# The last batch's split of x written where the shared expert reads it, in a layer of a gated scan and a mixture of experts

### What is the reference?

```
# scan part: d = sigmoid(decay)
projected = xn @ W_in.T
state[s]  = d * state[s-1] + (1 - d) * projected[s]     # along the 512 rows of a batch
attn      = states @ W_out.T + bias
# expert part: 32 experts of width 352, top 6 of each token, and a shared expert of width 704
scores = softmax(xn @ wg_router.T);  w, idx = top_k(scores, 6);  w = w / sum(w)
y      = sum over the 6 choices of  w * ((silu(xn @ w_gate[e]) * (xn @ w_up[e])) @ w_down[e])
shared = (silu(xn @ ws_gate) * (xn @ ws_up)) @ ws_down
out    = x + attn + y + shared
```

### What was edited?

The shared expert takes the batches in the order 3, 0, 1, 2 (`BATCH`). The split of batch 3 that `in_proj(3)` reads is written into `xT_hi[0]`, `xT_lo[0]` (`xb_of`), and the first units of the shared expert read it there; the second split of batch 0 by ScalarE and GpSimd is gone, and batch 0 is split in unit 0, in the buffer and at the place where batch 1 was. `xb_hi(3)` waits for `s_bst0` where it waited for `in_proj(2)`. Counts of `s_xt` and `s_xth` fall by one, TensorE's first two units wait for no `s_xt`, and the tiles of `out` are loaded and stored in the new order.

```diff
--- before.py
+++ after.py
@@ -63,6 +63,8 @@
 
 SH = 2 * B
 UNITS = SH + E
+BATCH = (B - 1,) + tuple(range(B - 1))
+TURNED = B - 1
 
 
 def rank_of(u):
@@ -97,6 +99,11 @@
 
 def column(u, t):
     return blocks_before(u) + t
+
+
+def shared_tile(t):
+
+    return TPB * BATCH[t // TPB] + t % TPB
 
 
 def weight_set(u):
@@ -347,6 +354,9 @@
                 return w_nar[:, s].rearrange("p c (h j f) -> p h c j f", h=2, j=2)[:, i]
             return w[:, s, W_DOWN:W_ALL]
 
+        def xb_of(b):
+            return xb if b < B - 1 else (xT_hi[0], xT_lo[0])
+
         def x_tile(t):
             return first4[:, t, :] if t < 4 else xring[:, t % 4, :]
 
@@ -455,17 +465,17 @@
             for i in range(4):
                 sp.wait_ge(s_bst[i], 16 * BASES)
             for t in range(4):
-                load_tile(t, tile_rows(out, t))
+                load_tile(t, tile_rows(out, shared_tile(t)))
 
             def store_shared(t):
                 sp.wait_ge(s_ysh, t + 1)
-                sp.dma_start(tile_rows(out, t), y_sb[t % 4]).then_inc(s_sst[t % 4], 16)
+                sp.dma_start(tile_rows(out, shared_tile(t)), y_sb[t % 4]).then_inc(s_sst[t % 4], 16)
 
             sp.wait_ge(s_order, 1)
             rank_set(0, SPLITS)
             for t in range(TPB):
                 store_shared(t)
-                load_tile(t % 4, tile_rows(out, t + 4))
+                load_tile(t % 4, tile_rows(out, shared_tile(t + 4)))
             for t in range(TPB, TILES):
                 if t == 2 * TPB:
                     sp.wait_ge(s_slots, TOPK)
@@ -552,8 +562,6 @@
             def low(dst, src, hi):
                 return g.tensor_tensor(dst, src, hi.bitcast(F32), ALU.subtract)
 
-            pool.wait_ge(s_xth, 1)
-            low(xT_lo[0][:], xnT[:, 0], xT_hi[0][:]).then_inc(s_xt, 1)
             for j in (GATE, UP):
                 pool.wait_ge(s_wh, j + 1)
                 low(split_part(w_lo, 0, j), raw_part(0, j), split_part(w_hi, 0, j)).then_inc(s_w0, 1)
@@ -619,12 +627,12 @@
             pool.wait_ge(s_zero, 32)
             for i in range(4):
                 pool.wait_ge(s_xns[i], 16 * TILES // 4)
-            pool.wait_ge(s_xt, B)
+            pool.wait_ge(s_xt, TURNED)
             gather(SH)
             gather(SH + 1)
             for u in range(SH, UNITS):
                 if u + 2 < UNITS:
-                    pool.wait_ge(s_xt, B + blocks_before(u + 1))
+                    pool.wait_ge(s_xt, TURNED + blocks_before(u + 1))
                     gather(u + 2)
                 if u == SH + 1:
                     for i in range(4):
@@ -646,7 +654,7 @@
                     g.tensor_copy(sidx[:], ids[:, bass.ds(col, 1)]).then_inc(s_gi, 1)
                     g.tensor_copy(swt[:], wts[:, bass.ds(col, 1)]).then_inc(s_gi, 1)
                     wait(s_gi, 3 * k + 3)
-                    wait(s_xt, k + B + XB_ALL)
+                    wait(s_xt, k + TURNED + XB_ALL)
                     pool.indirect_dma_start(
                         out=xe[:, 0, :], out_offset=None, in_=xn_rows[:, :],
                         in_offset=bass.IndirectOffsetOnAxis(ap=gidx[:], axis=0),
@@ -696,16 +704,13 @@
                                  ACT.Identity, scale=rstd[:, t:t + 1], bias=nmr[:, t:t + 1]
                                  ).then_inc(s_xn, 1)
 
-            def xg_hi(b):
-
-                act.wait_ge(s_xnT, TPB * (b + 1))
-                if b == 0:
-                    act.wait_ge(s_bst0, 64)
-                elif b == 1:
+            def xg_hi(i):
+
+                if i == 1:
                     act.wait_ge(s_st, DC * B)
                 else:
-                    act.wait_ge(s_ud, 6 * (b - 1))
-                copy(xT_hi[b % 2][:], xnT[:, b]).then_inc(s_xth, 1)
+                    act.wait_ge(s_ud, 6 * (i - 1))
+                copy(xT_hi[i % 2][:], xnT[:, BATCH[i]]).then_inc(s_xth, 1)
 
             def silu(q):
                 if q == 0:
@@ -747,10 +752,12 @@
 
             def xb_hi(b):
                 act.wait_ge(s_xnT, TPB * (b + 1))
-                if b >= 1:
+                if b == B - 1:
+                    act.wait_ge(s_bst0, 64)
+                elif b >= 1:
                     act.wait_ge(s_in, DC * b)
                 for c in range(DC):
-                    copy(xb[0][:, c, :], xnT[:, b, c, :]).then_inc(s_xbh, 1)
+                    copy(xb_of(b)[0][:, c, :], xnT[:, b, c, :]).then_inc(s_xbh, 1)
 
             def q(b, chunks=range(DC)):
                 for m in chunks:
@@ -798,7 +805,6 @@
             st_hi(1)
             q(2)
             xb_hi(3)
-            xg_hi(0)
             st_hi(2)
             q(3)
             act.wait_ge(s_in, DC * B)
@@ -979,7 +985,7 @@
                         if m == 0 and b == 0:
                             pe.wait_ge(s_wT, c + 1)
                         mm = three(p_gu[m % 2][:], [w[:, c, m::DC] for w in w_inT],
-                                   [v[:, c, :] for v in xb], c == 0, c == DC - 1)
+                                   [v[:, c, :] for v in xb_of(b)], c == 0, c == DC - 1)
                     mm.then_inc(s_in, 1)
                     if tiles and m == 0:
                         w_T(1, 2 * b)
@@ -1069,8 +1075,8 @@
                     gate_up_last(u)
                     return
                 q, n = 3 * u + c, tokens(u)
-                if c == 0:
-                    pe.wait_ge(s_xt, u // 2 + 1 if u < SH else B + blocks_before(u + 1))
+                if c == 0 and u >= 2:
+                    pe.wait_ge(s_xt, u // 2 if u < SH else TURNED + blocks_before(u + 1))
                 for j, pos, done in ((0, 2 * q, s_gd), (1, 2 * q + 1, s_ud)):
                     if c == 0 and u == 0:
                         pe.wait_ge(s_w0, j + 1)
@@ -1164,11 +1170,11 @@
             with pe.If(more > 0):
                 with pe.Fori(0, more) as k:
                     pe.wait_ge(s_xgn, k + 1)
-                    pe.wait_ge(s_xt, k + B + XB_ALL)
+                    pe.wait_ge(s_xt, k + TURNED + XB_ALL)
                     for c in range(DC):
                         last = t_.transpose(p_tx[:, c * P:(c + 1) * P], xe[:, 1, c::DC], ident[:])
                     last.then_inc(s_tx, 1)
-                    pe.wait_ge(s_xt, k + B + XB_ALL + 1)
+                    pe.wait_ge(s_xt, k + TURNED + XB_ALL + 1)
                     pe.wait_ge(s_w, SPLITS * k + SPLITS * (E + 2) + SPLITS)
                     for c in range(FC):
                         qk = 3 * k + 3 * UNITS + c
@@ -1453,9 +1459,9 @@
                     low(hT_lo[0:k, q % 2, 0:n], h_sb[0:k, 0:n], hT_hi[0:k, q % 2, 0:n]
                         ).then_inc(s_ht, 1)
 
-            def xg_lo(b):
-                dve.wait_ge(s_xth, b + 1)
-                low(xT_lo[b % 2][:], xnT[:, b], xT_hi[b % 2][:]).then_inc(s_xt, 1)
+            def xg_lo(i):
+                dve.wait_ge(s_xth, i)
+                low(xT_lo[i % 2][:], xnT[:, BATCH[i]], xT_hi[i % 2][:]).then_inc(s_xt, 1)
 
             def w_lo_T(i, c):
                 dve.wait_ge(s_wth, DC * i + c + 1)
@@ -1465,7 +1471,7 @@
             def xb_lo(b):
                 for c in range(DC):
                     dve.wait_ge(s_xbh, DC * b + c + 1)
-                    low(xb[1][:, c, :], xnT[:, b, c, :], xb[0][:, c, :]).then_inc(s_xb, 1)
+                    low(xb_of(b)[1][:, c, :], xnT[:, b, c, :], xb_of(b)[0][:, c, :]).then_inc(s_xb, 1)
 
             def scans(b, parts=()):
                 for m in range(DC):
@@ -1577,7 +1583,7 @@
                 i = blocks_before(u) + t
                 n = block_rows(u, t)
                 at_ = slice(t * P, t * P + n)
-                dve.wait_ge(s_xth, B + i + 1)
+                dve.wait_ge(s_xth, TURNED + i + 1)
                 low(xT_lo[u % 2][:, :, at_], xT_raw[u % 2][:, :, at_], xT_hi[u % 2][:, :, at_]
                     ).then_inc(s_xt, 1)
 
@@ -1685,7 +1691,7 @@
                         dve.wait_ge(s_wh, SPLITS * k + SPLITS * (E + 2) + j + 1)
                         low(split_part(w_lo, 0, j), raw_part(0, j), split_part(w_hi, 0, j)
                             ).then_inc(s_w, 1)
-                    dve.wait_ge(s_xth, k + B + XB_ALL + 1)
+                    dve.wait_ge(s_xth, k + TURNED + XB_ALL + 1)
                     low(xT_lo[0][:, :, 0:P], p_tx[:].rearrange("p (c t) -> p c t", c=DC),
                         xT_hi[0][:, :, 0:P]).then_inc(s_xt, 1)
                     for c in range(FC):
```

### What does the profiler show before the change?

How to read it: one execution, slowest core, us unless ns; L and a number is a source line. 1 busy time by engine, 2 the same in 40 slices (tenths; PEclk the granted TensorE clock), 3 DMA queues, 4 the chain that set the end, 5 groups by cost and what they waited for, 6 DMA issues and landing times.

```text
span 974.6 us, 14045 instructions
## 1 busy us (share of the span) xinstructions
PE 931.4 (96%) x4596; PEld 836.7 (86%) x4596; DVE 651.6 (67%) x1098; ACT 498.3 (51%) x853; POOL 516.9 (53%) x376
## 2 busy tenths in 40 slices
PE   6899979999999999999999999999999999999992
PEld 6798868888888888899999999999999899989891
DVE  6789987454533676877667766776677667667650
ACT  5543224222222355766566756676566566566641
POOL 6210257777740435656665666566547547546341
PEclk9899989999999999999999999999999999999996
DMA  9506236130232559999998998989999989999842
GB/s 331 165 1 218 87 110 206 38 88 1 87 97 90 145 192 295 252 226 217 227 247 244 227 233 216 285 214 221 246 258 239 252 245 249 255 246 245 207 55 37
DMA packets 125834, 182.59 MB, mean 187 GB/s; under 512 B 19012, under 2 KB 72900, under 8 KB 125760
## 3 DMA queue, kind: packets, MB, share of 16 engines
q1 hardware_dynamic: 97840, 126.14, 41.7%
q0 software_dynamic: 26704, 55.01, 28.1%
q10 hardware_dynamic: 1216, 0.53, 0.2%
HBM read 114.21 MB, written 40.85 MB: 159 GB/s over the span
## 4 chain that ended last, share of the span: by engine, by line
PE 55%; DMA 11%; DVE 10%; SPq 8%; issue 7%; POOL 5%; ACT 3%; ACTq 1%; POOLq 0%; DVEq 0%
PE p_gu L961 10%; PE p_gu L962 10%; PE p_gu L963 10%; SPq L369 8%; DMA xnT<-xn_rows,ids 7%; PE p_y L961 6%; PE p_y L962 6%; PE p_y L963 6%; DMA xnT<-xnT 3%; POOL xnT L599 3%; POOL out L613 2%; DVE w_lo L1214 2%; PE p_gu L1045 2%; PE p_gu L1043 2%; DVE scan L1475 1%
## 5 line engine op out<-in xcount | busy, mean ns | idle before, releaser
L613 POOL DMA_INDIRECT out<-rows,ids x112 | 204.0, 1822 | 221.4 <-ACT rows L672 197.0
L961 PE MATMUL p_gu<-xT_hi,w_hi 128*128 128x512 f32 (+12 forms) x800 | 280.5, 351 | 0.6 <-DVE xT_lo L1214 0.6
L963 PE MATMUL p_gu<-xT_hi,w_lo 128*128 128x512 f32 (+12 forms) x800 | 280.4, 351 | 0.0
L962 PE MATMUL p_gu<-xT_lo,w_hi 128*128 128x512 f32 (+12 forms) x800 | 280.3, 350 | 0.0
L599 POOL DMA_INDIRECT xnT<-xn_rows,ids x112 | 164.5, 1468 | 88.6 <-issue 33.3
L1214 DVE TENSOR_TENSOR w_lo<-raw,w_hi 128x1024 fp32r<-128x1024 f32 (+2 forms) x134 | 161.3, 1205 | 0.5 <-ACT w_hi L672 0.5
L961 PEld LDWEIGHTS p_gu<-xT_hi,w_hi 128*128 128x128 f32 x800 | 150.2, 188 | 12.0 <-DVE xT_lo L1214 1.0
L962 PEld LDWEIGHTS p_gu<-xT_lo,w_hi 128*128 128x128 f32 x800 | 150.3, 188 | 10.9
L963 PEld LDWEIGHTS p_gu<-xT_hi,w_lo 128*128 128x128 f32 x800 | 150.3, 188 | 7.2
L961 PE MATMUL p_y<-w_hi,hT_hi 128*128 128x512 f32 (+1 forms) x384 | 151.5, 395 | 4.9 <-DVE hT_lo L1214 2.0
L962 PE MATMUL p_y<-w_lo,hT_hi 128*128 128x512 f32 (+1 forms) x384 | 150.5, 392 | 0.0
(11 more groups left out here) (190 smaller groups left out, 1218.4 us busy)
## 6 DMA issues: line engine op xcount, KB each, us to landing
raw<-L_ffn_w_gate SPq DMA_DIRECT2D x32, 704.0 KB, 5.8
raw<-L_ffn_w_up SPq DMA_DIRECT2D x32, 704.0 KB, 7.8
xnT<-xnT SPq DMA_DIRECT2D x424, 48.0 KB
raw<-L_ffn_w_down SPq DMA_DIRECT2D x32, 512.0 KB
out<-rows SPq DMA_DIRECT2D x28, 256.0 KB, 3.3
xring<-L_attn_x SPq DMA_DIRECT2D x24, 256.0 KB, 3.6
raw<-L_ffn_w_down SPq DMA_DIRECT2D x32, 192.0 KB
xnT<-xnT SPq DMA_DIRECT2D x80, 64.0 KB
```

The source lines that it names most:

```text
L613: pool.indirect_dma_start(out=out[:, :], in_=y_sb[t][0:n, :], in_offset=None, out_offset=bass.IndirectOffsetOnAxis(ap=ids[0:n, col:col + 1 ...
L961: t_.matmul(dst, stat[0], mov[0], start=first, stop=False)
L962: t_.matmul(dst, stat[0], mov[1], start=False, stop=False)
L963: return t_.matmul(dst, stat[1], mov[0], start=False, stop=last)
```

### What were the times without the change?

| | |
|---|---|
| median of 3 runs | 976.37 us (974.53 to 980.57) |
| the profiled execution | 976.6 us, of which its span (first to last instruction) 974.6 us |
| TensorE busy (matmuls) | 931.4 us, 96% of the span |
| VectorE busy | 651.6 us, 67% |
| ScalarE busy | 498.3 us, 51% |
| GpSimd busy | 516.9 us, 53% |
| mean granted TensorE clock | 0.985 of full speed |

### What happened to the run time?

Run time went down by 0.56%.

The changed kernel takes 971.31 us (median of 20 runs, 968.37 to 976.45), the kernel before 976.29 us (20 runs, 972.83 to 981.19). The ratio is 0.9944, with a 95% interval of 0.9930 to 0.9959: 5.5 us faster, with 4.0 to 6.8 inside the interval. The forecast was 971.8.

What follows compares the result with a forecast made beforehand. VectorE's queue was taken to bound the end of phase 1; 4.40 us of stall removed plus 0.2 us of clock gave 4.6 us, so 976.4 - 4.6 = 971.8 us, range 968.5 to 975.0 us.

Steps and rivals of the forecast that it cites:

- the 4.40 us of GpSimd's stall: VectorE's xb_lo(3), end of phase 1: 6.89 us falls to 2.49 without GpSimd's subtraction, and all 4.40 us reach TensorE.
- clock 0.2: TensorE's tile 11 of out_proj: clock still falls, loss 1.7 us instead of 1.87, so 0.2 us gained.
- base of tile 8: VectorE addition that frees the accumulator for TensorE's tile 11: moves from 132.34 to 127.9 us.
- rival A: Clock stays up during TensorE's 2.82 us wait before tile 11: 6.3 us gained, 970.1 us; chance 0.35.
- TensorE's wait: Idle time before tile 11 of out_proj: falls from 6.15 to 2.82 us, so VectorE stays the bound.
- The idle time of 1.07 us at 104.47: TensorE's wait for a base addition in out_proj: vanishes, so out_proj(1) and in_proj(3) end 1.07 us earlier.
- The stall of the moved subtractions: GpSimd's two weight subtractions, moved to 119.46 us, stall VectorE's slot steps and fourth scan 4.28 us, same as before.
- ScalarE's copy: Removed xg_hi(0), 1.91 us, followed by 9.40 us of idleness: lies in idle time, costed at nothing.
- C: Stall of xb_lo(3) not GpSimd's doing, or it meets another GpSimd instruction: no gain, 976.4 us; chance 0.03.
- B: Routed part, DMA 94% busy, gives the gain back, all or most: 975 to 976.4 us; chance 0.10.
- D: Routed part's transfers meet less well, gathers and scatters shifted against weight loads: 1.4 us slower, 977.8 us; chance 0.04.
- E: Moved subtractions hit VectorE's fourth scan or base addition in full: 972.3 us; chance within the forecast's 0.45.

Runs made afterwards that it cites:

- e1_later: Kernel before with one more wait, so GpSimd's subtraction for batch 0 starts only after xb_lo(3) is done; ratio to before 0.9955.
- e2_again: Changed kernel with batch 0's second split put back (ScalarE copy, GpSimd subtraction, result unread); ratio to before 0.9995.
- e6_write_only: Changed kernel plus three GpSimd memsets of 128x2048, which write but don't read, beside xb_lo(3); ratio to before 0.9917.
- e5_act_only: Changed kernel with only ScalarE's 128x2048 copy put back, no GpSimd subtraction; ratio to before 0.9900 from 4 runs.
- e10_act: Same kernel as e5_act_only (changed kernel plus ScalarE's copy alone), run a second time; ratio to before 0.9963 from 12 runs.
- e7_early_now: e3_early without GpSimd's wait for xb_lo(3), so its early weight subtractions start sooner; ratio to before 0.9946.
- e8_after: The changed kernel itself, unaltered, measured again in another job; ratio to before 0.9946, median 969.92 us.
- e3_early: Changed kernel with first gate and up weights split early, ScalarE after xb_hi(3), GpSimd after xb_lo(3); ratio to before 0.9901, in a second job 0.9888.
- e4_fill: Changed kernel with 11 unread 128x512 matmuls filling TensorE's wait before tile 11; ratio to before 0.9948.

### Why was the prediction right?

**The mechanism and its place.** VectorE's queue bound the end of phase 1, and the 4.40 us of GpSimd's stall were on the path. e1_later gives it back without removing anything, e2_again takes it away again, e6_write_only shows what kind of work stalls.

**The sum.** Forecast: VectorE 4.40 us, clock 0.2, together 4.6. Measured in the profiles: `xb_lo(3)` 6.89 - 2.47 = 4.42; base of tile 8 at 129.30 - 1.42 = 127.88 (forecast 127.9); tile 11 4.46 us instead of 4.60, so 0.14 for the clock; the stretch 4.60 shorter. In the times of the runs the gain is 5.0 by the medians and 5.5 by the ratio; its interval, 4.0 to 6.8, holds 4.6 and leaves rival A (6.3) inside as well. So the mechanism and the 4.40 us are confirmed by the profiles; that the median lies within 0.5 us of the forecast is in part luck. The prediction also took 1% as what a measurement can tell from no change; 20 runs of each kernel told 0.56% from none.

**Small misses.** TensorE's wait was 3.05, forecast 2.82: TensorE came to tile 11 at 126.99 - 1.42 = 125.57 and not at 125.86. The idle time of 1.07 us at 104.47 was worth 1.36: matmuls follow each other by 0.23 us although each is shown with 0.39, and the one ahead of the wait started at 103.02, so the wait delayed TensorE by 1.22; the matmul behind the wait was followed after 0.34 instead of 0.23. GpSimd's weight subtractions came at 119.23 by the same clock, forecast 119.46. The stall of the moved subtractions, 4.26, was put at 4.28 with bounds 3.8 to 4.77. The rule of the Trainium skill's page "SBUF — State Buffer", section "Who interferes with whom", would have allowed the 4.77. They were not reached; a likely reason, not shown, is that VectorE could finish the step under way when GpSimd began (120.58 to 120.77, GpSimd from 120.65). Costing ScalarE's copy and the wait for `s_bst0` at nothing was right (e5_act_only; no idle time before 95.61).

**The clock, case A.** I chose between "falls" and "stays up" by the distance of 2.82 us to two rows, and gave "stays up" 0.35. Both happen with one and the same kernel: it fell after 3.04 us in e5_act_only and stayed up after 3.03 in e10_act; and it fell after 1.85 in e7_early_now. The forecast was right in the profiled execution, but by luck: the reason given for it, the length of the wait alone, doesn't hold, and what decides is open. The likeliest case and A are better seen as a mixture of one kernel's executions than as two answers.

**Rivals.** C (the long piece is slow for itself) is out by e1 and e2. B and D, a gain lost or turned round in the routed part, did not happen: the ratio of 20 runs is below one, and e8_after repeats it in another job. E, the whole 4.77 us on VectorE, did not happen either: it was 4.26. From the first gather to the last matmul it is 642.40 us before and 640.43 in the changed kernel, but the other profiles have 639.2 to 644.9 for the same code, so these 1.97 us are no part of the change. They and the 1.42 us at the start nearly cancel: 4.60 - 1.42 + 1.97 = 5.15, and the spans differ by 5.1.

### What carries over to other kernels?

An engine that has time to spare (GpSimd sat idle for 35.77 us before its subtraction) can still hold up the one that binds: look in the binding engine's timeline for one instruction that takes several times what its sisters of the same shape take, then look what ran beside it. Before removing such work, move it: beside steps with an operand in PSUM it cost at most 1 us, and one wait (e3_early against e7_early_now) was worth 5.08 us of the stretch, as much as the whole change. And a moved buffer can free a later step from its wait, which may be worth as much again: e3_early takes 4.88 us off the stretch beyond the 4.60 of the change.

### What was not expected of the hardware?

**The scatter between executions starts before the change.** `xb_hi(3)` started anywhere from 92.98 to 99.10 us, in kernels whose instructions up to there are the same. The granted clock of the first 80 us goes along with it: 0.96 where it starts at 92.98 to 94.19 (seven profiles), 0.91 at 95.61, 97.52 and 98.44, 0.89 at 98.92 and 99.10. The last column but two is the clock; these are the windows of the changed kernel and of e4_fill, the first late by 1.42 us, the other by 4.91:

```profile
0.00:80.00 80.00, 67.35 (x365) 62.41 (x366) 58.64 (x127) 36.66 (x62) 26.91 (x44) 0.91 0.45 158
```

```profile
0.00:80.00 80.00, 66.31 (x349) 61.81 (x350) 56.21 (x107) 36.77 (x62) 26.74 (x44) 0.89 0.46 155
```

That is up to 6 us, more than the effect studied, and so a single time, or a single profile's absolute times, could have shown the change with either sign. Why the clock is lower in some executions is open.

**Small steps of other kinds are held up too.** The stall is not one of subtractions: a scan took 3.35 instead of 1.23 us, a 128x32 step with a scalar operand and one tensor input in SBUF 1.02 and 1.14 instead of 0.18.
